# Attention rewritten: values projected by token and moved by DMA, mixing in quarters of the array, the output product one pair later

## What was changed

Values are no longer projected channels-first per pair. For two pairs at a time they are projected tokens-first (tokens as the stationary operand, 256 value columns as the moving one) into `v_two`. For local pairs the two shifted copies come from four SBUF-to-SBUF DMAs; for sorted pairs the own values are written to DRAM and read back by tile, and so are the mixed values. Of the four rounds of transposes only the keys' is left. The bucket sums are products of the summed input with the weights. Mixed keys are made by 64x64 products, mixed values by four products of 512 columns; ScalarE alone reads them. The mixing of a sorted pair now stands at the end of the pair before it, and the output product of a pair behind the scores of the next. The loops are unrolled, and the second batch's normalisation stands within the last pair of the first batch. Weights have staging tiles of their own.

```diff
-    v_t = sb("v_t", [P, SEQ + 2 * BK])
-    v_by_t = sb("v_by_t", [P, SEQ])
-    v_bk = sb("v_bk", [P, BK // 2, P])
-    v_tok = [sb(f"v_tok{i}", [P, ST, P]) for i in range(2)]
+    v_two = sb("v_two", [P, 2, ST, P])
+    v_by_tile = [sb(f"v_by_tile{i}", [P, ST, P]) for i in range(2)]
+    own_rows = nc.dram_tensor("a_own_rows", (2, SEQ, P), F32, kind="Internal").ap()
+    mixed_rows = nc.dram_tensor("a_mixed_rows", (SEQ, P), F32, kind="Internal").ap()
...
+        def shifted_values(i):
+            src = v_two[:, i % 2]
+            sp.dma_start(v_by_tile[0][BK:P], src[0:P - BK]).then_inc(v_moved[0], 16)
...
+        def write_own():
+            for ab in range(2):
+                sp.dma_start(own_rows[ab].rearrange("(p m) c -> p m c", m=ST), v_two[:, ab]).then_inc(v_written, 16)
+        def write_mixed(n):
+            sp.wait_ge(mix_read, n * 8 + 8)
+            sp.dma_start(mixed_rows.rearrange("(p m) c -> p m c", m=ST), v_mixed[:]).then_inc(mixed_written, 16)
+        def read_values(i):
+            by_tile = own_rows[i % 2].rearrange("(t p) c -> p t c", p=P)
+            for half in (slice(0, ST // 2), slice(ST // 2, ST)):
+                sp.dma_start(v_by_tile[0][:, half], by_tile[:, half]).then_inc(v_moved[0], 16)
+        def read_mixed(i):
+            sp.wait_ge(mixed_written, (sort_number(i) + 1) * 16)
+            by_tile = mixed_rows.rearrange("(t p) c -> p t c", p=P)
+            for half in (slice(0, ST // 2), slice(ST // 2, ST)):
+                sp.dma_start(v_by_tile[1][:, half], by_tile[:, half]).then_inc(v_moved[1], 16)
...
+        def project_values(d):
...
+                for k in range(2):
+                    m = 2 * j + k
+                    for kc in range(DC):
+                        if local:
+                            ys = [y[:, kc, m * P:(m + 1) * P] for y in (y_hi, y_lo)]
+                        else:
+                            ys = [y[:, kc, m:m + ST * (P - 1) + 1:ST] for y in (y_hi, y_lo)]
+                        mm = passes(ring[:, j % 4, k * D:(k + 1) * D], ys, (wv_hi[:, kc, :], wv_lo[:, kc, :]), kc == 0, kc == DC - 1)
+                mm.then_inc(v_done, 1)
...
+        def bucket_sums(i):
+            pe.wait_ge(att_ready, i * 4)
+            for kind in range(2):
+                for kc in range(DC):
+                    mm = pe.matmul(quad[:, 3, kind * NB:(kind + 1) * NB], w_stage[:, kind, kc * P:(kc + 1) * P], y_sum[:, kc, :],
...
+        def mix(i):
...
+                for m in range(8):
+                    for h in range(2):
+                        for r in range(2):
+                            rows = slice(h * NB, (h + 1) * NB)
+                            mm = pe.matmul(quad[r * DH:(r + 1) * DH, h * 2 + half, m * NB:(m + 1) * NB],
+                                           k_bk[rows, half * 8 + m, r * DH:(r + 1) * DH], r_t[rows, r * NB:(r + 1) * NB], start=True, stop=True)
+                mm.then_inc(mix_done, 2)
...
+                    mm = pe.matmul(quad[:, r * 2 + half, :].rearrange("p (m c) -> p m c", c=DH), r_wide[:, r].rearrange("p u h -> p (u h)"),
+                                   v_two[:, i % 2, half * 8:half * 8 + 8, r * DH:(r + 1) * DH], start=True, stop=True)
...
+        def attend(i):
+            v = [v_by_tile[0], v_two[:, i % 2], v_by_tile[1]] if local else v_by_tile
+            for w in range(2):
+                pe.wait_ge(v_moved[w], moved_by(i))
...
+        # TensorE
+        for i in range(N):
+            nxt, local = i + 1, is_local(i)
+            scores(i, 0)
+            scores(i, 1)
+            if i:
+                out(i - 1)
+            if local:
+                scores(i, 2)
+                scores(i, 3)
+            if nxt < N:
+                if nxt % PAIRS == 0:
+                    normalise(nxt // PAIRS)
+                project(nxt, 0)
+                project(nxt, 1)
+            attend(i)
+            if mixes(nxt):
+                bucket_sums(nxt)
+                turn(nxt)
+                logits(nxt)
+            if with_values(i):
+                project_values(nxt // 2)
+            if mixes(nxt):
+                mix(nxt)
+        out(N - 1)
...
+        # VectorE
+            less_maximum(i, 0)
+            if i:
+                add_out(i - 1, 0, 4)
+            less_maximum(i, 1)
+            if i:
+                add_out(i - 1, 4, 8)
+            if nxt < N and nxt % PAIRS == 0:
+                normalise(nxt // PAIRS)
+            probabilities(i, 0)
+            probabilities(i, 1)
+            if local:
+                for u in (2, 3):
+                    less_maximum(i, u)
+                for u in (2, 3):
+                    probabilities(i, u)
...
+            low_attended(i)
+            if mixes(nxt):
+                sorting(sort_number(nxt))
```

More of the change, by code:

```diff
@@ L731, in attention @@
     mix_done = sem("mix_done")
[L732 to L735, removed]
+    mix_read = sem("mix_read")
+    mixed_written = sem("mixed_written")
+    s_done = sem("s_done")
+    s_read = sem("s_read")
     s_masked = sem("s_masked")
[L737 to L746, removed]
+    s_max_done = sem("s_max_done")
+    s_sub_done = sem("s_sub_done")
+    s_exp_done = sem("s_exp_done")
+    s_sum_done = sem("s_sum_done")
+    s_inv_done = sem("s_inv_done")
+    s_norm_done = sem("s_norm_done")
+    p_ready = sem("p_ready")
+    pv_done = sem("pv_done")
     att_hi_ready = sem("att_hi_ready")
@@ L750, in attention, with is_local, sort_number, units_before @@
     x_added = sem("x_added")
+    N = BATCH * PAIRS
     UNITS = {True: 4, False: 2}
     TILES = {True: ST // 4, False: ST // 2}
-    PER = {True: 12, False: 16}
     BLOCKS = {True: 3, False: 2}
     SCALE = {True: 1.0, False: DH ** -0.5}
[L758 to L777, removed]
+    def is_local(i):
+        return i % PAIRS < LOCAL_PAIRS
+    def sort_number(i):
+        return i // PAIRS * SORT_PAIRS + i % PAIRS - LOCAL_PAIRS
+    def units_before(i):
+        return sum(UNITS[is_local(k)] for k in range(i))
+    def mixes(i):
+        return i < N and not is_local(i)
+    def moved_by(i):
+        return 32 * (i + 1)
+    def with_values(i):
+        return i % 2 == 1 and i + 1 < N
     block = ctx.enter_context(nc.Block())
@@ L784, in _ @@
         sp.dma_start(w_stage[:], io["wa"][0]).then_inc(w_loaded, 16)
[L786 to L793, removed]
-            sp.wait_ge(wo_ready, i + 1)
-            sp.dma_start(w_stage[:], io["wa"][(i + 1) % PAIRS]).then_inc(w_loaded, 16)
-        pairs(sp, start, body)
-        sp.wait_ge(w_loaded, 16 * (BATCH * PAIRS + 1))
+        sp.dma_start(wv_stage[:], io["wv"][0]).then_inc(wv_loaded, 16)
@@ L825, in split_out_weights @@
[L825 to L848, removed]
@@ L849, in _, with normalise @@
-        pairs(pool, start, body)
+        pool.memset(v_by_tile[0][:, 0, :], 0.0)
+        pool.memset(v_by_tile[1][:, ST - 1, :], 0.0).then_inc(pads_ready, 1)
+        split_weights(1)
+        split_value_weights(1)
+        for i in range(1, N):
+            if i + 1 < N:
+                split_weights(i + 1)
+            split_out_weights(i)
+            if i % 2 == 0 and i + 2 < N:
+                split_value_weights(i // 2 + 1)
     @block.scalar
     def _(act):
-        def start(b):
+        def normalise(b):
@@ L871, in start, with read_projection @@
                 act.activation(y_hi[:, :, g * G:(g + 1) * G], quad[:, (g % 2) * 2:(g % 2) * 2 + 2, :], ACT.Copy).then_inc(y_hi_ready, 1)
[L872 to L880, removed]
+        def read_projection(i, kind):
+            for g in range(SG):
+                act.wait_ge(proj_done, i * 8 + (kind * SG + g + 1))
+                if g == 0 and i:
+                    act.wait_ge(s_done, units_before(i))
+                src = ring[:, g, :]
                 if kind == 0:
                     ins = act.activation(q_t[:, g * G:(g + 1) * G], src, ACT.Copy)
-                elif kind == 1:
+                else:
                     nb = G // BK
@@ L952, in _, with read_values @@
-        pairs(act, start, body)
+        def read_values(d):
+            for j in range(8):
+                act.wait_ge(v_done, d * 8 + (j + 1))
+                if j == 0 and d:
+                    if is_local(2 * d - 1):
+                        act.wait_ge(v_moved[0], moved_by(2 * d - 1))
+                        act.wait_ge(v_moved[1], moved_by(2 * d - 1))
+                    else:
+                        act.wait_ge(v_written, (sort_number(2 * d - 1) // 2 + 1) * 32)
+                act.activation(v_two[:, :, 2 * j:2 * j + 2, :], ring[:, j % 4, :].rearrange("p (m a c) -> p a m c", m=2, a=2), ACT.Copy).then_inc(v_read, 1)
@@ new lines, in read_sums, with read_turned @@
+        def read_sums(n):
+            act.wait_ge(sums_done, n + 1)
+            act.activation(sums[:], quad[:, 3, 0:2 * NB].rearrange("p (k u) -> p k u", k=2), ACT.Copy).then_inc(sums_read, 1)
+        def read_turned(i):
+            n = sort_number(i)
+            for c in range(4):
+                act.wait_ge(turned, n * 4 + (c + 1))
```

(272 more changed lines are left out.)

444 lines of the change are left out of this document (189 added, 255 removed).

## The computation

```python
q = _merge_heads(x @ w_q, h); k, v = split(x @ w_kv)        # 16 heads of 64; heads 0-3 local, 4-15 sorted
# local: each block of 32 tokens (64 blocks; views of 2048 tokens as 64 x 32) attends to itself and both neighbours
dots = einsum('bnie,bnje->bnij', blq, blk); attn = softmax(dots); local_out = einsum('bnij,bnje->bnie', attn, blv)
# sorted: a 64x64 mixing of the blocks, then each attends to its mixed and its own block
feats = concatenate([bq.sum(2), bk.sum(2)], -1)
R = softmax(relu(einsum('bud,bdv->buv', feats, W)))
bk_r = einsum('buv,bvtd->butd', R, bk); bv_r = einsum('buv,bvtd->butd', R, bv)
dots2 = einsum('buie,buje->buij', bq, concatenate([bk_r, bk], 2)) * dh ** -0.5
sink_out = einsum('buij,buje->buie', softmax(dots2), concatenate([bv_r, bv], 2))
return concatenate([local_out, sink_out], 1).transpose(...).reshape(b, t, h * dh) @ w_out + b_out
```

## The kernel as it stood

| | |
|---|---|
| time, median of 3 | 3063.28 us (3060.32 to 3071.69) |
| profiled execution: time, span | 3070.97 us, 3069.2 us |
| TensorE busy, whole span | 2831.4 us (92%) |
| VectorE, ScalarE busy, whole span | 2000.1 us (65%), 1550.7 us (51%) |
| granted TensorE clock, mean of the span | 0.961 |
| attention: first transpose of the normalisation | 1357.2 us |
| attention: start of the last residual addition | 2347.2 us |
| 1385 to 2320 us: TensorE busy, granted clock | 826.15 us, 0.97 |

### One profiled run, no edit

One profiled execution on the slowest core, in us unless ns is written; L12 is line 12 of the kernel. 1 busy time (PEld: TensorE's weight loads), 2 busy tenths in 40 slices (PEclk: granted clock), 3 DMA queues, 4 the chain that ended last, 5 costly groups with the idle time before them and its releaser, 6 DMA issues. The chain is left out here.

```text
span 3069.2 us, 57261 instructions
## 1 busy us (share of the span) xinstructions
PE 2831.4 (92%) x21302; PEld 2466.4 (80%) x21302; DVE 2000.1 (65%) x3190; ACT 1550.7 (51%) x2565; POOL 659.9 (22%) x526
## 2 busy tenths in 40 slices
PE   5999999999999999968899977899996999999997
PEld 4788888888888888857788766787876888899997
DVE  3577777777777777775767574875766434455452
ACT  1556655555666555645454544445553323355542
POOL 4111111111111111130201100111011154135443
PEclk7999999999999999989999998999997799999998
DMA  6200000000000000000000000000001112134332
GB/s 163 58 11 10 11 10 11 11 10 11 7 10 10 10 10 10 7 14 1 17 9 8 15 8 9 9 9 15 8 15 48 60 37 40 41 98 93 93 90 25
DMA packets 55482, 86.87 MB, mean 28 GB/s; under 512 B 8839, under 2 KB 35310, under 8 KB 55368
## 3 DMA queue, kind: packets, MB, share of 16 engines
q1 hardware_dynamic: 32816, 62.31, 6.7%
q0 software_dynamic: 16560, 16.89, 3.9%
q10 hardware_dynamic: 5992, 6.12, 0.7%
HBM read 62.30 MB, written 28.27 MB: 30 GB/s over the span
## 5 line engine op out<-in xcount | busy, mean ns | idle before, releaser
L309 ACT ACTIVATE t_h<-t_ps_h,t_b 128x512 f32<-128x512 f32 x384 | 265.9, 693 | 475.2 <-issue 389.0
L578 DVE TENSOR_TENSOR t_h_lo<-t_h,t_h_hi 128x512 fp32r<-128x512 f32 x384 | 264.9, 690 | 138.2 <-ACT t_h_hi L310 137.3
L378 PE MATMUL t_ps_h<-t_a_hi,t_w_hi 128*128 128x512 f32 x768 | 314.2, 409 | 12.6 <-ACT t_h_hi L310 10.8
L380 PE MATMUL t_ps_h<-t_a_hi,t_w_lo 128*128 128x512 f32 x768 | 300.7, 392 | 0.0
L378 PE MATMUL t_ps_y<-t_h_hi,t_w_hi 128*128 128x512 f32 x768 | 300.4, 391 | 0.0
L379 PE MATMUL t_ps_h<-t_a_lo,t_w_hi 128*128 128x512 f32 x768 | 300.2, 391 | 0.0
L380 PE MATMUL t_ps_y<-t_h_hi,t_w_lo 128*128 128x512 f32 x768 | 300.0, 391 | 0.0
L379 PE MATMUL t_ps_y<-t_h_lo,t_w_hi 128*128 128x512 f32 x768 | 299.0, 389 | 0.0
L310 ACT ACTIVATE t_h_hi<-t_ps_h,t_b 128x512 fp32r<-128x512 f32 x384 | 264.0, 688 | 0.0
L1688 PE MATMUL e_ps<-e_f_hi,e_w_hi 128*128 (+2 forms) x704 | 252.3, 358 | 0.0
L1690 PE MATMUL e_ps<-e_f_hi,e_w_lo 128*128 (+2 forms) x704 | 249.4, 354 | 0.0
(11 more groups left out here) (273 smaller groups left out, 7019.5 us busy)
## 6 DMA issues: line engine op xcount, KB each, us to landing
e_w_stage<-in_we SPq DMA_DIRECT2D x64, 384.0 KB, 3.1
t_w_stage<-in_wf SPq DMA_DIRECT2D x56, 256.0 KB, 2.6
a_w_stage<-in_wa SPq DMA_DIRECT2D x17, 512.0 KB, 3.5
rows_for<-t_fill ACTq DMA_DIRECT2D x5, 910.0 KB
e_xr<-rows_for SPq DMA_DIRECT2D x7, 650.0 KB
out<-e_ht SPq DMA_DIRECT2D x8, 512.0 KB, 3.2
out<-e_yo POOLq DMA_DIRECT2D x8, 512.0 KB
t_a<-in_wqo SPq DMA_DIRECT2D x6, 512.0 KB, 5.9
```

The lines of the kernel that those rows point to most:

```text
L309: act.activation(h32[:, m % 2, :], ps_h[:, m % 2, :], ACT.Relu, bias=b1[:, l, m:m + 1])
L378: pe.matmul(out, lhs[0], rhs[0], start=start, stop=False)
L380: return pe.matmul(out, lhs[1], rhs[0], start=False, stop=stop)
L578: dve.tensor_tensor(h_lo[:, m, :], h32[:, m % 2, :], h_hi[:, m, :].bitcast(F32), ALU.subtract).then_inc(h_lo_ready, 1)
```

## Expected

TensorE was taken to bound the attention stage, with the chain setting the pace after the change. Shorter sorted and local pairs and moved normalisation gave some 935 us instead of 990, 10 given back: 3018 us, between 2972 and 3066.

## On the chip

Change in run time: +3.2%.

The changed kernel takes 3161.4 us (3157.24 to 3168.19, 4 runs) against 3065.85 us for the kernel before on the same chip: ratio 1.0316, 95% interval 1.0302 to 1.0329. It is 96 us slower. The attention stage now ends with a residual addition that starts at 2448.9 us instead of 2347.2; the whole loss lies in this stage.

The account below looks back on a forecast made before the run.

Parts of the forecast that it names:

- The step that failed: Value projection in the attention stage: projecting values by token was to cost the same columns as before.
- The chain: Sorted pair, scores through softmax to mixing, one after the other: 50 us without value projection, 58 with, 54 on average.
- The strongest way to slower: Sorted pairs' mixed values through memory: 8 us waiting for each of 12 pairs, ending about 3110 us; slower 0.17.
- the sum: Attention stage, all gains together: some 935 us instead of 990, with 10 us given back for unseen waits.
- the term of 10 us for unseen waits: Attention stage: 10 us given back on top of some 935 us, for waits the prediction didn't see.
- 6 us or more off each local pair: Local pairs: the last product of a pair fills the wait for the softmax, 49 us instead of 55 or more.

## Review

### Why the prediction was wrong

The prediction was 3018 us, faster; the kernel takes 3161.4 us against 3065.9. The main cause is the price of the sorted pairs' value projection (52 us), the second the traffic of the values' moves, which holds up TensorE's own instructions (39 us).

**The step that failed** is the sentence that projecting values by token costs the same columns as before. The count of columns was right. But for sorted pairs the 128 tokens that make the stationary operand are every sixteenth column of the input, and loading it takes 0.32 us instead of 0.19, so that a product starts every 0.22 us instead of every 0.12: 21.2 us instead of 11.4 for each of six projections. This is the largest part of the loss: with the tokens read side by side, and nothing else changed, the kernel took 3109.2 us, 52 us less. The chain gives these products no other engine's wait to hide behind, so that nearly all of it is length of the pair. In a run with six strides the products stayed at 0.12 us at a stride of two 4-byte elements and took 0.18 at three, 0.22 to 0.24 at four and beyond. The Trainium skill, "Advanced Engine Details and Errata", section "SBUF Cachelines", says that the local memory is read in lines of 16 bytes and that two hits on a line are needed for full speed; two elements of 4 bytes at stride 2 share such a line, at stride 4 none do. The six strides agree.

**The strongest way to slower was the right suspect with the wrong mechanism.** It was that the attended products would wait for the mixed values to come back from memory, at 8 us a pair. They don't: in the sorted pair that starts at 1604.5 us the values land some 16 us ahead of their use, and no wait for them is in the trace. But with one sixteenth of those bytes moved, the kernel took 3122.7 us, 39 us less: while 3 MB move, TensorE stops in the midst of the scores, up to 4.8 us at a time and 28.4 us in all in the sorted pairs; with the small moves 3.8 us are left. No term of the sum held this. Instructions come by DMA as well, in fetches of 16,384 bytes, and the changed kernel with its unrolled loops has 115 of them on TensorE's queue where the kernel before had 76. In each of the twelve stalls in the stage's scores TensorE goes on 1.3 to 1.7 us after such a fetch has ended. The Trainium skill, "Runtime: NRT & Kernel Launch", section "Instruction fetch mechanics", calls the cost of crossing into a next block of instructions "mostly hidden". Under this traffic it wasn't hidden. That the queue is TensorE's was read from its count, which rose to 117 when 306 products were added to TensorE alone; by what the moves hold the fetch up, the runs don't show.

The two together account for the measured loss: with tokens side by side and one sixteenth of the bytes at once, the kernel took 3068.5 us, ratio to before 1.0006 (0.9992 to 1.0020).

**Right was the chain.** The prediction had counted a sorted pair as one chain, from the scores over the softmax, with the residual additions inside it, to bucket sums and mixing. In that same run, without the two costs, the second of a pair's two attended products (units) started 30.4 to 31.7 us after the scores and the bucket sums 36.2 to 38.0 us after them; 30.5 and 36 had been forecast. Pairs took 51.4 to 55.5 us without a value projection (50 forecast) and 58.6 to 60.1 with one (58). With TensorE's gaps filled by products whose results nobody reads, at a granted clock of 1.00, they took 49.3 to 49.9 and 58.6 to 59.1.

**Too small was the term of 10 us for unseen waits.** The prediction gave 10 us back for waits that it didn't see. Without the two costs the kernel is still 50 us above the forecast. The prediction had no term for the clock. Behind new gaps of 2 to 3 us on TensorE the granted clock stood in part at its lower level: in the changed kernel an attended unit took 5.40 us instead of 3.77 (mean clock 0.69), sixteen transposes 3.36 instead of 1.98 (0.57). The mean clock over the pairs was 0.91 in the changed kernel and 0.92 without the two costs. The products without use in the gaps raised it to 0.96 and took 32 of those 50 us away: 3036.5 us, 1% below the kernel before. The last 18 us lie outside these sorted pairs, which then took about their forecast. The forecast had 6 us or more off each local pair (49 instead of 55 or more). From scores to scores the first local pair of a batch took 49.8 and 53.0 us in that run, where the kernel before took 57.1 and 58.3; but the second, behind whose attended product the first sorted pair's bucket sums, mixing and value projection now stand (22 us), took 79.1 and 78.2 where the kernel before took 75.1 and 72.4. The four together are thus some 20 us short of that term; no run tested it alone.

The attention stage, from its first transpose to its last residual addition, was to fall from 990 to 945 us (935 and the 10 given back). Without the two costs it took 993 us, and with the gaps filled besides 962. So the gain from fewer transposes and from a chain laid over the pair's end shows only where the gaps are filled, and the changed kernel pays 52 us for a strided operand, 39 us for the traffic of its values, and about 30 us for gaps that cost clock.

### What to carry to other kernels

Before counting a product's columns, look at how its stationary operand lies in memory: for 4-byte data a stride of four elements or more nearly doubled the time of a product with 256 moving columns (0.12 to 0.22 us and more). Moving work from an engine to DMA isn't free though the data come in time: here the traffic held up the instructions of the busiest engine, which stopped between two of its own products. A bound engine that is given less work but new gaps may get slower in the work that is left; read the granted clock of the stretch, not only the busy share.

### What the runs showed that I had not expected

Useless products in TensorE's gaps, 306 of 512 columns (10 in each of 15 pairs, 8 in 12, 10 more in 6), made the kernel 32 us faster (3068.5 to 3036.5 us), with the mean granted clock of the pairs from 0.92 to 0.96. A stride of two elements costs a stationary load nothing (0.12 us a product), one of sixteen no more than one of four (0.22 and 0.23 us a product). Stalls of up to 4.8 us in straight code, with no semaphore behind them, came and went with the DMA traffic (28.4 and 3.8 us), each with a fetch of instructions that ended 1.3 to 1.7 us before TensorE went on.
